# A transformer block pair on one core: attention's first scores, the first router's drain and thirty fillers between the layers

**Trace summary.** How to read it: one execution, slowest core, us unless ns; L and a number is a source line. 1 busy time by engine, 2 the same in 40 slices (tenths; PEclk the granted TensorE clock), 3 DMA queues, 4 the chain that set the end, 5 groups by cost and what they waited for, 6 DMA issues and landing times.

```text
span 225.5 us, 4570 instructions
## 1 busy us (share of the span) xinstructions
PE 191.5 (85%) x1451; PEld 153.5 (68%) x1451; DVE 135.6 (60%) x554; ACT 108.5 (48%) x277; POOL 89.1 (39%) x109
## 2 busy tenths in 40 slices
PE   8498989999996379999999998999799189995940
PEld 2367768888893245999999998544377137994940
DVE  3768957778966884666655666260669874331220
ACT  2404455555456631788888888200447204662420
POOL 2760100000001027577777763301015047777750
PEclk9979999999999659999999999999999769999795
DMA  5999990000000001199739990060000513498200
GB/s 150 289 435 429 431 411 18 12 15 12 13 15 25 15 0 58 41 293 399 262 91 321 339 238 29 13 185 0 3 0 1 186 28 115 120 231 301 56 20 5
DMA packets 13279, 31.59 MB, mean 140 GB/s; under 512 B 2487, under 2 KB 6997, under 8 KB 12613
## 3 DMA queue, kind: packets, MB, share of 16 engines
q1 hardware_dynamic: 10773, 26.21, 32.0%
q0 software_dynamic: 2480, 5.05, 9.0%
HBM read 28.11 MB, written 3.67 MB: 141 GB/s over the span
## 4 chain that ended last, share of the span: by engine, by line
PE 65%; DVE 17%; issue 6%; DMA 5%; POOL 3%; ACT 1%; POOLq 1%; SPq 0%; DVEq 0%
PE psT L1235 12%; PE psO L1518 10%; PE psS L1486 9%; PE psO L1371 6%; PE psS L1349 5%; PE psT L1486 4%; DMA out<-vblk,dest 3%; PE psT L1360 3%; PE psS L1501 2%; PE psT L1277 2%; DVE stat L560 2%; PE psX L1469 1%; DMA x<-in_x 1%; POOL out L509 1%; PE psS L1350 1%
## 5 line engine op out<-in xcount | busy, mean ns | idle before, releaser
L502 POOL DMA_INDIRECT xs<-rows,token x38 | 36.9, 971 | 30.6 <-DVE token L771 18.5
L462 POOL TENSOR_TENSOR rstd<-rstd,neghalf 128x1 f32<-128x1 f32 (+1 forms) x14 | 10.5, 750 | 78.5 <-DVE rstd L567 78.5
L1235 PE MATMUL psT<-idle_ones 128*128 128x512 bf16 x128 | 33.3, 423 | 1.0 <-POOL idle_ones L450 1.0
L1235 PEld LDWEIGHTS psT<-idle_ones 128*128 128x128 bf16 x128 | 13.5, 107 | 18.3 <-issue 6.4
L509 POOL DMA_INDIRECT back<-vblk,dest x20 | 20.1, 1007 | 11.0 <-issue 5.5
L1371 PEld LDWEIGHTS psO<-vblk,probT 128*128 128x128 f32 x160 | 19.2, 192 | 0.1
L1104 ACT ACTIVATE prob<-prob 128x616 f32<-128x616 f32 x16 | 11.5, 717 | 16.1 <-DVE prob L674 16.1
L1371 PE MATMUL psO<-vblk,probT 128*128 128x18 f32 (+1 forms) x160 | 19.0, 259 | 0.0
L1518 PE MATMUL psO<-over_w,xbo 128*128 128x128 f32 x128 | 18.0, 286 | 1.0 <-DVE vblk L931 1.0
L1156 ACT ACTIVATE xbo<-psS,w 128x128 f32<-128x128 f32 x32 | 9.1, 368 | 17.5 <-PE psS L1501 17.5
L1518 PEld LDWEIGHTS psO<-over_w,xbo 128*128 128x128 f32 x128 | 16.4, 201 | 1.4 <-DVE vblk L931 1.4
(11 more groups left out here) (231 smaller groups left out, 415.2 us busy)
## 6 DMA issues: line engine op xcount, KB each, us to landing
over_w<-in_wgu SPq DMA_DIRECT2D x12, 412.0 KB, 4.8
over_w<-in_dw SPq DMA_DIRECT2D x12, 324.0 KB, 5.9
wgu<-in_wgu SPq DMA_DIRECT2D x2, 1648.0 KB, 10.7
dw<-in_dw SPq DMA_DIRECT2D x1, 2592.0 KB, 18.1
w<-in_w SPq DMA_DIRECT2D x1, 2576.0 KB, 27.6
w<-in_w SPq DMA_DIRECT2D x1, 2048.0 KB, 23.2
over_w<-in_w SPq DMA_DIRECT2D x4, 322.0 KB, 6.1
kblk<-back SPq DMA_DIRECT2D x8, 128.0 KB, 2.3
```

The source lines that it names most:

```text
L502: pool.indirect_dma_start(xs[t % RING][:, 0:width], None, source, bass.IndirectOffsetOnAxis(ap=token[l][:, t:t + 1], axis=0)).then_inc(gat ...
L1235: pe.matmul(bank[:, :].rearrange("p (k t) -> p k t", k=4), idle_ones[:, :], idle_ones[:, :].unsqueeze(1).broadcast_to([P, 4, P]), start=Tr ...
```

**Starting point.**

| | before |
|---|---|
| time, median of 3 | 226.08 us (224.01 to 226.29) |
| profiled execution | 227.32 us, span 225.5 us |
| TensorE busy | 191.5 us (85%) |
| VectorE / ScalarE / GpSimd busy | 135.6 / 108.5 / 89.1 us |
| fillers, line 1235 into `psT` | 128, 33.3 us |
| granted TensorE clock, 142 to 157 us | 1.00 |
| granted TensorE clock, 76 to 84 us | 0.50 |

**Computes.**

```python
x = x + cross_attention(layernorm(x), ctx)      # 16 heads of 8, LayerNorms of its own, Wq, Wk, Wv, Wo
xf = layernorm(x)                               # first mixture: top 2 of 8 experts, 128 -> 408 -> 128
scores = softmax(xf @ gate_w.T + gate_b)
top_w, top_idx = top_k(scores, 2);  top_w = top_w / top_w.sum()
x = x + sum_e comb[:, e] * (silu((xf @ gw_e.T + gb_e) * (xf @ uw_e.T + ub_e)) @ dw_e.T + db_e)
x = x + softmax(layernorm(x) @ ctx.T / sqrt(128)) @ ctx
xr = layernorm(x)                               # second mixture: top 1 of 8 experts, 128 -> 512 -> 128
x = x + (gelu(xr @ w1_e + b1_e) @ w2_e + b2_e)  # e = argmax(xr @ wr + br)
```

**Change tried.** It does four things. The first scores stand in TensorE's list ahead of the values that go into `vblk`, and GpSimd makes the second half of batch 0's masked keys, which VectorE made. `WARM_BETWEEN` is 30, not 70. The tail of the attention loop is written out in an order of its own; the last two turned probability blocks and the last heads use other PSUM banks, and the drain has four single fillers. The gate logits are made from the residual rows turned directly, with centred gate weights, and VectorE scales them by the reciprocal deviation; the normalised rows, which the gather still needs, are made by GpSimd. The first router has two groups of four chunks, not groups of 3, 3, 1 and 1; of its one-hot matrices ScalarE makes the first group's, and VectorE the second group's, after the table values.

```diff
-WARM_BETWEEN = 70
+WARM_BETWEEN = 30
-WARM_TAIL = (2, 1)
+WARM_TAIL = 1
-ACT_ONEHOTS = [(0, 0), (0, 1)]
-GROUPS = [[(0, 3), (3, 6), (6, 7), (7, 8)], [(0, 4), (4, 8)]]
+ACT_ONEHOTS = [(0, 0)]
+GROUPS = [[(0, 4), (4, 8)], [(0, 4), (4, 8)]]
...
             pool.wait_ge(kT_ready, 1)
+            pool.tensor_tensor(kblk[:, 0, HH:, :], kT[:, 0:1, :].broadcast_to([P, HH, M]),
+                               cst("headmask")[:, HH:].unsqueeze(2).broadcast_to([P, HH, M]), ALU.mult
+                               ).then_inc(kblk_ready[1], 1)
...
             for c in range(C):
                 root(rstd1[:, c:c + 1])
+                pool.wait_ge(rstd_ready, roots[0])
+                pool.tensor_scalar(xf[:, c, :], x1[:, c, :], mv1[:, c, 0:1], rstd1[:, c:c + 1],
+                                   ALU.subtract, ALU.mult).then_inc(xf_ready, 1)
...
-                dve.tensor_tensor(lg[:, a:b, :], logit[:, a:b, :], gateb_row.unsqueeze(1).broadcast_to([P, b - a, E]),
-                                  ALU.add).then_inc(lg_ready, 1)
+                dve.wait_ge(logit_ps, c + 1)
+                dve.wait_ge(rstd_ready, 3 + c + 1)
+                dve.scalar_tensor_tensor(out=lg[:, c, :], in0=logit[c], scalar=rstd1[:, c:c + 1], in1=gateb_row,
+                                         op0=ALU.mult, op1=ALU.add).then_inc(lg_ready, 1)
...
+            picks(0, 0)
+            residual(C - 3)
+            heads(C - 2)
+            gate_logits(C - 4)
+            places(0, 0)
+            residual(C - 2)
+            heads(C - 1)
+            gate_logits(C - 3)
+            residual(C - 1)
+            gate_logits(C - 2)
+            gate_logits(C - 1)
+            picks(0, 1)
+            places(0, 1)
...
-            values(0)
             pe.wait_ge(kT_ready, 1)
             queries(1, psX)
...
+            for g in range(G):
+                scores(g)
+                if 1 <= g <= B:
+                    values(g - 1)
...
+            turn(G - 2)
+            project(C - 3)
+            gate_logits(C - 4)
+            attend(G - 3)
+            turn(G - 1)
+            ranks(0, 0)
+            heads_turned(C - 2)
+            rows_turned_for_gate(C - 3)
+            attend(G - 2)
+            project(C - 2)
+            attend(G - 1)
+            gate_logits(C - 3)
+            rows_turned_for_gate(C - 2)
+            heads_turned(C - 1)
+            keep_warm(WARM_TAIL, b0)
+            gate_logits(C - 2)
+            project(C - 1)
+            keep_warm(WARM_TAIL, b0)
+            rows_turned_for_gate(C - 1)
+            keep_warm(WARM_TAIL, b0)
+            gate_logits(C - 1)
+            keep_warm(WARM_TAIL, b0)
+            ranks(0, 1)
```

More of the change, by code:

```diff
@@ L236, in two_blocks @@
         mis_onT, mis_out, mis_xT = psX[:, 0:128], psX[:, 128:256], psX[:, 256:384]
-        logit = b3[:, 256:256 + C * E].rearrange("p (c e) -> p c e", e=E)
+        logit = [b3[:, 256 + E * c:256 + E * (c + 1)] for c in range(C)]
+        logit[C - 2] = b4[:, 0:E]
+        heads_in = [psO] * (C - 1) + [b2]
+        x1T_in = [mis_xT] * (C - 2) + [b5[:, 0:P]] * 2
+        probT_in = [psT] * (G - 2) + [psS[0], psT]
         logit1 = [t[:, 384:384 + CB * E].rearrange("p (c e) -> p c e", e=E) for t in (psX, psO)]
@@ L612, in _ @@
             dve.wait_ge(kT_ready, 1)
[L613 to L619, removed]
+            queries(0, psO)
+            dve.tensor_tensor(kblk[:, 0, 0:HH, :], kT[:, 0:1, :].broadcast_to([P, HH, M]),
+                              cst("headmask")[:, 0:HH].unsqueeze(2).broadcast_to([P, HH, M]), ALU.mult
+                              ).then_inc(kblk_ready[0], 1)
             queries(1, psX)
@@ L653, in values, with gate_logits @@
                 last.then_inc(vblk_ready, 1)
-            def gate_logits(a, b):
-                if a == 0:
+            def gate_logits(c):
+                if c == 0:
                     dve.wait_ge(rows_s, 32)
-                dve.tensor_tensor(lg[:, a:b, :], logit[:, a:b, :], gateb_row.unsqueeze(1).broadcast_to([P, b - a, E]),
-                                  ALU.add).then_inc(lg_ready, 1)
+                dve.wait_ge(logit_ps, c + 1)
+                dve.wait_ge(rstd_ready, 3 + c + 1)
+                dve.scalar_tensor_tensor(out=lg[:, c, :], in0=logit[c], scalar=rstd1[:, c:c + 1], in1=gateb_row,
+                                         op0=ALU.mult, op1=ALU.add).then_inc(lg_ready, 1)
             def scores(g):
@@ L667, in scores @@
                 link(dve.tensor_reduce(smax[:, g % 2, :], s, AX.X, ALU.max))
-                if g >= 11 and g % 2:
-                    gate_logits((g - 11) // 2, (g - 11) // 2 + 1)
+                if g >= 9 and g % 2:
+                    gate_logits((g - 9) // 2)
                 if g == 0:
@@ L678, in heads @@
             def heads(c):
-                o = psO[:, 0:H * OW].rearrange("p (h w) -> p h w", h=H)
+                o = heads_in[c][:, 0:H * OW].rearrange("p (h w) -> p h w", h=H)
                 dve.wait_ge(o_ps, 2 * c + 2)
@@ L696, in residual @@
                 stats(x1[:, :, :], stat1, mv1, rstd1, range(c, c + 1))
-            def rows_for_gate(c):
-                dve.wait_ge(rstd_ready, 3 + c + 1)
-                normal(xf[:, c, :], x1[:, :, :], mv1, rstd1, c).then_inc(xf_ready, 1)
             def picks(l, i):
@@ L704, in picks @@
                 n, choices = b - a, (2, 1)[l]
-                if l == 0 and i == 0:
+                if l == 0:
                     dve.wait_ge(lg_ready, b)
                     dve.wait_ge(const2_s, 16)
[L708 to L711, removed]
                 else:
@@ L749, in places @@
                 else:
[L750 to L757, removed]
+                    dve.tensor_copy(lanef[:, a:b, js], lane[:, a:b, js])
                 link(dve.tensor_tensor(tilef[:, a:b, js], slot[:, a:b, js], lane[:, a:b, js], ALU.subtract))
@@ L767, in places @@
                 last.then_inc(spread_ready[l], 1)
+                if (l, i) not in ACT_ONEHOTS:
+                    if l == 1 and i == 0:
+                        dve.wait_ge(table2_ps[0], 1)
+                    for c in range(a, b):
+                        for j in range(choices):
+                            last = dve.tensor_scalar(onehot[:, c, j, :], counts[:, 2 * P:3 * P], lanef[:, c, j:j + 1],
+                                                     None, ALU.is_equal)
+                        last.then_inc(onehot_ready[l], 1)
             def rows_of(l, table, a, b):
@@ L869, in _ @@
                 if g == 2:
-                    plain_context()
-                    centred_gates()
                     query_stats(1)
@@ L874, in _ @@
                     query_rows(range(CB, C))
+                    plain_context()
+                    centred_gates()
                 if g == 5:
                     queries(2, psX)
-                if g >= 8 and g % 2 == 0 and (g - 8) // 2 < C:
-                    rows_for_gate((g - 8) // 2)
-                if g >= 4 and g % 2 == 0 and (g - 4) // 2 < C:
+                if g >= 4 and g % 2 == 0:
                     heads((g - 4) // 2)
-                if g >= 6 and g % 2 == 0 and (g - 6) // 2 < C:
+                if g >= 6 and g % 2 == 0:
                     residual((g - 6) // 2)
[L883 to L887, removed]
+            picks(0, 0)
[11 more added lines that the diff above has]
+            places(0, 1)
             weights_apart()
@@ L1047, in gate_rows @@
                     act.wait_ge(logit_ps, c - 1)
-                act.copy(xfT[:, c % 2, :], mis_xT).then_inc(xfT_ready, 1)
+                act.copy(xfT[:, c % 2, :], x1T_in[c]).then_inc(xfT_ready, 1)
             onehot_steps = [0]
@@ L1092, in _, with probabilities_turned, heads_turned @@
                 values_context(b)
-            for g in range(G + 8):
+            def probabilities_turned(g):
+                act.wait_ge(pT_ps, g + 1)
+                if g >= 2:
+                    act.wait_ge(o_ps, g - 1)
+                act.copy(probT[:, g % 2, :], probT_in[g][:, 0:WP]).then_inc(pT_ready, 1)
+            def heads_turned(c):
+                act.wait_ge(onT_ps, c + 1)
+                if 1 <= c < C - 1:
+                    act.wait_ge(xfT_ps, c)
+                if c >= 1:
+                    act.wait_ge(out_ps, c)
+                act.activation(onT[:, c % 2, :], mis_onT, ACT.Identity, bias=vec("bv")).then_inc(onT_ready, 1)
@@ L1095, in _ @@
+            for g in range(G):
                 if g == 5:
                     query_rows(2, psX)
[L1097 to L1119, removed]
+                if g == 6:
+                    heads_turned(0)
+                if g >= 7 and g % 2 == 1:
+                    heads_turned((g - 5) // 2)
+                    gate_rows((g - 7) // 2)
+                if g >= 2:
+                    probabilities_turned(g - 2)
+                act.wait_ge(sub_ready, g + 1)
+                act.activation(prob[:, g % 3, 0:W], prob[:, g % 3, 0:W], ACT.Exp).then_inc(exp_ready, 1)
@@ L1120, in _ @@
+            probabilities_turned(G - 2)
```

(95 more changed lines are left out.)

**After the run.** The edit saved 4.3% of the run time.

The changed kernel takes 215.8 us (median of four runs, 214.68 to 218.12), against 225.19 us for the kernel before in the same runs: 9.4 us less. The ratio is 0.957, with a 95% interval of 0.948 to 0.965. The time lies in the forecast range, 1.6 us above the point. Some executions of one kernel are over 1.5% slower at a lower granted clock; medians here are of all runs, ratios and their intervals of the others.

A forecast was written before the change was run, and what follows sets the result against it. The prediction took TensorE's own list as the limit between the layers and added savings at three successive places: 6.4 + 4 + 1.5 = about 12 us, giving 214.2 us, 8 times in 10 between 210.5 and 219.0.

The forecast's parts named there:

- forty fillers fewer between the layers: Between the layers: with thirty fillers the transposes start when VectorE is done, about 150.5 instead of 157.02, 6.4 us less.
- The drain of the first router: First router, last residual to tokens: 7.3 us in place of 10.7; with work ahead of the residual, 4 us less.
- perhaps 1 us: Last heads before the first router's drain: no wait for one probability bank; extra transpose and logits cost about half.
- The start: First scores no longer wait behind 2.47 us of value work; 1.5 us less, counted for TensorE's idle time.
- The clock: Between the layers: TensorE idle for only some 2 us behind thirty fillers, full clock expected to hold.
- The strongest rival: Fewer fillers halve TensorE's clock in drain and between layers, eating the 12 us: near 229 us; slower by over 1%, 0.03.

**Why the forecast held, and which terms were off.**

**The main cause: forty fillers fewer between the layers.** The forecast said that TensorE's own list held up the second attention, and that thirty fillers in place of seventy would bring its transposes forward by 6.4 us (its two times, 157.02 and 150.5, differ by 6.5), until they wait for VectorE. The traces show 6.57 us from first filler to last transpose (15.71 before, 9.14 after), and the transposes now wait for VectorE. The kernel before with that one number changed took 217.77 us against 225.69, 7.5 us less by the ratio of the runs, while the whole change gives 9.4. In its trace the stretch gave 6.8 us. This term was right in mechanism and size. It could be read from two rows: VectorE's last rows at 150.33, the first transpose at 157.02, and nothing but fillers on TensorE in between.

**The drain of the first router: right mechanism, 3.15 us in place of 4.** The forecast had 7.3 us from the last residual to the tokens, in place of 10.7; it took 7.59 (71.18 to 78.77), and 7.57 to 7.60 in the three other kernels that have this drain, at full and at half clock. Even the parts fit, counted as the forecast did up to the start of the logits at 72.70: residual to logits 1.52 us where 1.5 was estimated, logits to tokens 6.07 where the terms gave 5.8. One group of four in place of three groups in a row, and logits that need no normalised row, do that; which of the two gives how much was not run apart. The part that failed is what was to come ahead of the residual: "perhaps 1 us" because the last heads no longer wait for one probability bank, with half of it off for an extra transpose and logits in the loop. The last scores start at the same time in both kernels (58.52 and 58.59) and so does the last residual (70.89 in both), so nothing was won there. The sum had put the clock at nothing, and the clock took it. With four fillers left of thirteen, TensorE's granted clock fell to 0.55 in the stretch from 66 to 68 us, where it was 1.00 before, and the last product with the spread values took 2.16 us in place of 1.19. In the changed kernel with GpSimd's additions to x moved, the clock fell behind that product (1.19 us), and last scores to last residual took 11.40 us, against 12.59 in the changed kernel: so half the clock cost 1.2 us. With ten fillers put back in the drain, six of them ahead of that product as in the kernel before, the clock stayed at 1.00 to 76 us and this stretch took 12.02 us, against 12.66 before. So the new order is worth some 0.6 us there, as forecast, the fillers left out are worth as much again, and half the clock took both; that the bank is the reason is not shown. Putting fillers back returned half of what the clock had cost: the tokens came 0.58 us earlier, and the kernel, at 216.58 us, was not faster.

**The start: forecast 1.5 us, measured nothing.** The forecast took the scores' wait behind 2.47 us of value work for idle time to be won. The failed step is that idle time of TensorE at the start would simply be taken out. The first scores did start 3.35 us earlier. But the new order made VectorE centre the context, 0.47 us of work, at 13.61, while GpSimd added the bias to x from 13.11 to 15.61. The centring took 2.08 us and ended at 15.69, just behind GpSimd. Behind it in VectorE's list stood the next maximum, its subtraction and then the spread values, which TensorE needed before it could go on; TensorE stood idle for 2.44 us, its clock fell (0.57 from 18 to 22 us), and the fourth scores started 0.80 us later than in the kernel before. With GpSimd's additions moved behind that stretch the centring took 0.47 us, the fourth scores started 2.73 us earlier, the last scores 2.87 us earlier, and the kernel took 212.11 us, of which another 1.2 us is the drain's clock. Of the 2.73 us, 1.66 come from the earlier spread values (15.48 for 17.14), and about 1.1 from one product and one turn that ran at full clock (1.38 + 0.74 us for 1.94 + 1.30). So the new order is worth something, and one overlap ate it. How much depends on the clock at the old start: its 2.47 us of value work took 1.35 us at full clock, in the trace of the kernel before with thirty fillers between the layers, and there the last scores came at 56.92. Against that trace the new start without the overlap (55.72) wins 1.2 us, against the kernel before (58.52) 2.8 us; with the overlap (58.59) it loses 1.7 us or wins nothing. With the old start put back the changed kernel took 215.59 us, within 0.2 us of the changed one, in runs 6 us apart.

The Trainium skill, page "SBUF — State Buffer", section "SBUF: two separate sides", says that VectorE, in instructions of certain kinds, and GpSimd share one pair of ports by an exclusive lock, held for a whole instruction, and that the loser blocks rather than slows. The trace agrees: the centring ends 0.08 us behind GpSimd's last addition, and takes 0.47 us when that is elsewhere. VectorE's maximum over scores in PSUM took 0.80 us while GpSimd made keys (at 12.05 us) and 0.79 with GpSimd at rest (at 17.60).

**The clock.** The forecast expected TensorE to keep its full clock over the short idle time behind thirty fillers. In the profile of the changed kernel it did: 1.00 from 139 to 160 us. In the kernel before with thirty fillers, and in the changed kernel with the old start, the profiled execution had a dip in the second attention (0.68 from 154 to 157, 0.57 from 155 to 158), which cost 1.4 us each: 10.10 us from first scores to first residual, where the other traces have 8.73. So it holds in some executions and not in others. The strongest rival, a loss of the clock that would eat all of the gain and more, did come in the drain and now and then in the second attention, at 1 to 1.5 us a time, not 12.

**Luck in the number.** The forecast was 12 us less than 226.08; the saving was 9.4. The kernel before measured 225.19 in the later runs, and that hides 0.9 us of the 2.5 us by which the saving fell short.

What stays open is how much the new start gives in the time of the kernel as changed, because the old start is one of two lengths: 0.67 of the clock from 12 to 15 us in the kernel before, 1.00 in the kernel with thirty fillers, whose code there is the same. Open too is what sets the moment at which the clock falls in the drain: 66 us in the changed kernel and 65.5 with GpSimd's additions moved, though there the work was 2.9 us ahead.

**What to carry to other kernels.**

Fillers in an in-order list are work like any other: compare the end of each block of them with the time at which the data behind it stand, and cut the block there; here that was two rows, and most of the gain. Before bringing work forward, ask what the engine that takes its result will be doing at the new time: here that was an overlap with an addition on GpSimd that held VectorE up for 1.6 us and cost 2.9 us of attention. A serial chain shortened in the middle, like four groups cut to two, keeps its gain, and could be summed from the durations of its links.

**What the runs showed of the hardware that was not expected.**

TensorE's clock fell while the engine was busy: in the changed kernel to 0.55 from 66 us on, after 5.87 busy us of 6, none of them fillers; with six fillers among the same work up to the last product with the spread values, and eight behind it in place of four, it held until 76 us. The busy row of the profile alone did not tell that it would fall.

An addition on GpSimd kept a VectorE instruction of 0.47 us waiting until 2.08 us had gone by, and its end fits GpSimd's end within 0.1 us. The profile shows it as VectorE being busy, not as a wait, so only the comparison of one instruction's duration in two traces brings it out.
